# Feed-forward of an adaLN block: pair 0 by eight plain products, mixing moved behind pairs 0 and 1, down weights split once

**Profiler page.** How to read it: one execution, slowest core, us unless ns; L and a number is a source line. 1 busy time by engine, 2 the same in 40 slices (tenths; PEclk the granted TensorE clock), 3 DMA queues, 4 the chain that set the end, 5 groups by cost and what they waited for, 6 DMA issues and landing times.

```text
span 1710.9 us, 18372 instructions
## 1 busy us (share of the span) xinstructions
PE 1389.5 (81%) x6482; PEld 1112.2 (65%) x6482; DVE 943.1 (55%) x1448; ACT 618.0 (36%) x1003; POOL 893.2 (52%) x867
## 2 busy tenths in 40 slices
PE   8899999955746658548977999887889898899963
PEld 4677777744535546437856778766768786788742
DVE  6677777652134434425645577554666565567660
ACT  5466666623232232222422433322334232342420
POOL 2777777754535564452447553345754334541444
PEclk9999999987877878869998999998899999999986
DMA  6334444376765654576356564735765564444212
GB/s 236 119 101 135 138 137 135 109 245 223 237 219 186 192 177 141 157 224 232 138 172 195 184 219 146 283 126 176 229 218 167 202 252 135 155 153 152 71 49 80
DMA packets 195036, 292.87 MB, mean 171 GB/s; under 512 B 10628, under 2 KB 154500, under 8 KB 180108
## 3 DMA queue, kind: packets, MB, share of 16 engines
q1 hardware_dynamic: 172492, 145.06, 27.5%
q0 software_dynamic: 22464, 146.81, 24.4%
HBM read 207.93 MB, written 83.90 MB: 171 GB/s over the span
## 4 chain that ended last, share of the span: by engine, by line
PE 52%; POOL 16%; DMA 13%; issue 6%; DVE 5%; ACT 5%; SPq 2%; POOLq 0%; ACTq 0%; DVEq 0%
PE bank L1354 17%; PE bank L1355 16%; PE bank L1356 16%; DMA wmix_scratch<-mix 4%; POOL hs_lo L571 3%; POOL mix L502 3%; DMA x_piece<-x_scratch 3%; DMA mix<-in_w_down_dram 2%; POOL y L583 2%; DMA mix<-in_w_gu_dram 1%; POOL banks_r L526 1%; SPq L351 1%; ACT mix_hi L755 1%; POOL wd_lo L498 1%; PE bank L1425 1%
## 5 line engine op out<-in xcount | busy, mean ns | idle before, releaser
L1354 PE MATMUL bank<-acts,ring 128*128 128x512 f32 x896 | 366.2, 409 | 137.1 <-ACT keep_u L827 81.3
L1355 PE MATMUL bank<-acts,ring 128*128 128x512 f32 x896 | 362.6, 405 | 0.0
L1356 PE MATMUL bank<-acts,ring 128*128 128x512 f32 x896 | 362.3, 404 | 0.0
L1354 PE MATMUL bank<-wd_hi,hs_hi 128*128 128x512 f32 x512 | 219.0, 428 | 132.7 <-POOL hs_lo L571 111.7
L571 POOL TENSOR_TENSOR hs_lo<-hidden,hs_hi 128x512 fp32r<-128x512 f32 x128 | 182.8, 1446 | 266.0 <-ACT hs_hi L854 265.9
L1354 PEld LDWEIGHTS bank<-acts,ring 128*128 128x128 f32 x896 | 177.4, 198 | 183.6 <-issue 138.9
L1354 PEld LDWEIGHTS bank<-wd_hi,hs_hi 128*128 128x128 f32 x512 | 104.3, 204 | 170.7 <-POOL hs_lo L571 99.6
L1355 PE MATMUL bank<-wd_lo,hs_hi 128*128 128x512 f32 x512 | 213.7, 417 | 0.0
L1356 PE MATMUL bank<-wd_hi,hs_lo 128*128 128x512 f32 x512 | 211.8, 414 | 0.0
L498 POOL TENSOR_TENSOR wd_lo<-mix,wd_hi 128x1024 fp32r<-128x1024 f32 x32 | 78.2, 2446 | 250.4 <-ACT wd_hi L748 250.4
L1355 PEld LDWEIGHTS bank<-acts,ring 128*128 128x128 f32 x896 | 177.3, 198 | 37.3
(11 more groups left out here) (139 smaller groups left out, 2533.9 us busy)
## 6 DMA issues: line engine op xcount, KB each, us to landing
ring<-wmix_scratch POOLq DMA_DIRECT2D x64, 1024.0 KB, 8.3
ring<-wmix_scratch POOLq DMA_DIRECT2D x64, 768.0 KB, 5.6
acts<-amix_scratch POOLq DMA_DIRECT2D x28, 1024.0 KB, 8.9
mix<-in_w_down_dram SPq DMA_DIRECT2D x32, 512.0 KB, 4.8
wmix_scratch<-mix_hi SPq DMA_DIRECT2D x32, 448.0 KB, 3.3
wmix_scratch<-mix SPq DMA_DIRECT2D x32, 448.0 KB, 4.3
amix_scratch<-mix_hi SPq DMA_DIRECT2D x32, 448.0 KB, 3.3
amix_scratch<-mix SPq DMA_DIRECT2D x32, 448.0 KB, 4.3
```

The costliest lines, as they stand in the source:

```text
L1354: nc.tensor.matmul(out_, stat[0], mov[0], start=start, stop=False, skip_group_check=resumed)
L1355: nc.tensor.matmul(out_, stat[0], mov[1], start=False, stop=False, skip_group_check=resumed)
L1356: return nc.tensor.matmul(out_, stat[1], mov[0], start=False, stop=stop, skip_group_check=resumed)
```

**Old kernel.**

- median of 3 runs: 1712.47 us (1711.41 to 1713.39)
- profiled execution: 1712.72 us, its span 1710.9 us
- PE / PEld busy: 1389.5 us (81%) / 1112.2 us (65%)
- DVE / ACT / POOL busy: 943.1 (55%) / 618.0 (36%) / 893.2 us (52%)
- chain that ended last: PE 52%, POOL 16%, DMA 13%, issue 6%, DVE 5%, ACT 5%
- DMA: 292.87 MB in 195036 packets, mean 171 GB/s

**Reference program.**

```python
def reference(x, Wq, Wo, bank_weights, memories, memory_norms, w_gate, w_up, w_down, c, wmod):   # L0_... inputs
    mod = (_silu(c) @ wmod).reshape(c.shape[0], 6, 1, -1)
    sa, ca, ga, sb, cb, gb = (mod[:, 0], mod[:, 1], mod[:, 2], mod[:, 3], mod[:, 4], mod[:, 5])
    ga = (2 * (ga >= 0) - 1) * jnp.maximum(jnp.abs(ga), 0.25)
    gb = (2 * (gb >= 0) - 1) * jnp.maximum(jnp.abs(gb), 0.25)
    h = _layernorm(x) * (1 + ca) + sa                       # x: (4, 1024, 512) float32
    # attention read-out: q = h @ Wq.T, sigma_q = elu(q) + 1, four memory banks
    #   a = sigma_q @ memories / clip(sigma_q @ memory_norms), mixed by softmax(bank_weights)
    x = x + ga * (combined @ Wo.T)
    h = _layernorm(x) * (1 + cb) + sb
    # feed-forward: w_gate, w_up (512, 2048), w_down (2048, 512)
    g = _silu(h @ w_gate) * (h @ w_up)
    g_sparse = _sparsify_2to4(g)       # of each 4 neighbours the 2 largest in size are kept
    return x + gb * (g_sparse @ w_down)
```

**Modification.**

- Pair 0 is computed by the eight plain products of a unit (four accumulated pairs of products, 12 matmuls each), from blocks that were only split, not mixed. Three pairs of PSUM banks rotate over its (unit, side) steps. Pairs 1 to 3 keep the seven products.
- All 16 units' weight blocks (32 rounds), the h2 blocks of pair 0 (8) and w_down of chunks 0 and 1 (8) are split, six rounds per tile, in the first part, through a ring of six raw and three high buffers.
- The mixing rounds of pair 1's activations, of all weights, and the splits of w_down's chunks 2 and 3 run during pairs 0 and 1, those of pairs 2 and 3 later; a round is combined in one unit step and split and stored in the next (ring of three).
- w_down's split halves are kept in DRAM, and each chunk loads both (2 MB) with one transfer.
- `hidden` has five and six slots per side in place of eight, x1_piece and the x1 load are doubled, y blocks are finished a little later, and in the last item the high and low parts go to free places in `acts`, with VectorE finishing the last tile from x1 blocks loaded ahead.

```diff
-ACT_STEP = 5
+MIX_RING = 3
+SPLIT_RING = 6
+SLOTS_OF = (5, 6)
...
+    wmix_dram = nc.dram_tensor("wmix_scratch", (UNITS, P, OPS + 1, 2, KH, P), F32, kind="Internal").ap()
+    wd_dram = nc.dram_tensor("wd_scratch", (CHUNKS, P, 2, J, D), F32, kind="Internal").ap()
...
+        others = weight_rounds(*range(UNITS)) + down_rounds(0, 1)
+        firsts = [("B", kk, q) for kk in range(KH) for q in range(S)]
+        SPLITS = []
+        for t in range(NT):
+            here = firsts[2 * t - 6:2 * t - 4] if 3 <= t < 7 else []
+            take = PER_TILE - len(here)
+            SPLITS += others[:min(3, take)] + here + others[min(3, take):take]
+            others = others[take:]
...
+        ROUNDS, AT_STEP = [], {}
+        weights_left, downs_left = weight_rounds(*range(UNITS)), down_rounds(2, 3)
+        acts_left = {p: act_rounds(p) for p in range(1, NP)}
+        TAKE = {0: [(0, 2, 0)] * 4 + [(1, 0, 1)] * 8 + [(2, 0, 0)] * 4,
+                1: [(2, 0, 0)] * 8 + [(0, 2, 0)] * 4,
+                2: [(0, 0, 0)] * 2 + [(0, 1, 0)] * 8}
+        for n in range(UNITS * NP):
+            p, u = divmod(n, UNITS)
+            w, a, d = (TAKE.get(p, []) + [(0, 0, 0)] * UNITS)[u]
+            here = weights_left[:w] + (acts_left[p + 1][:a] if a else []) + downs_left[:d]
+            weights_left, downs_left = weights_left[w:], downs_left[d:]
+            if a:
+                acts_left[p + 1] = acts_left[p + 1][a:]
+            AT_STEP[n] = list(range(len(ROUNDS), len(ROUNDS) + len(here)))
+            ROUNDS += here
...
+        def split_of(m, side, j):
+            if m < ITEMS - 1:
+                return hs_hi[:, j], hs_lo[:, j]
+            o = (P1, P5)[side]
+            return acts[:, o, j // KH, j % KH], acts[:, o + 1, j // KH, j % KH]
+        def plain_bank(u, side, which):
+            return bank[2 * ((SIDES * u + side) % 3) + which][:]
...
+            for t in range(NT):
                 ra = PER_TILE * t
-                if ROUNDS[ra][:2] == ("A", 0):
-                    sp.wait_ge(h2_out, 16 * SIDES)
-                mix_load(ra)
-                mix_load(ra + 1)
-                store_x1(t - 1)
-                mix_store(ra)
-                if t + 2 < NT:
+                if t > 0:
+                    split_store_low(ra - 1)
+                for r in range(ra, ra + 3):
+                    split_store_high(r)
+                if t > 0:
+                    store_x1(t - 1)
+                split_store_low(ra)
+                split_store_low(ra + 1)
+                if t > 0 and t + 2 < NT:
                     sp.wait_ge(xn2_done, 4 * t)
                     sp.wait_ge(x1_out, 16 * t)
                     sp.dma_start(xr[place(t + 2)][:], x_t[t + 2]).then_inc(x_in[place(t + 2)], 16)
-                mix_store(ra + 1)
-                store_h2(t - 1)
-            t = NT - 1
-            ra = PER_TILE * t
-            mix_load(ra)
-            mix_load(ra + 1)
-            store_x1(t - 1)
-            mix_store(ra)
-            mix_load(ra + 2)
-            mix_store(ra + 1)
-            mix_load(ra + 3)
-            mix_store(ra + 2)
-            store_h2(t - 1)
-            mix_load(ra + 4)
-            mix_store(ra + 3)
+                for r in range(ra + 3, ra + 6):
+                    split_store_high(r)
+                if t > 0:
+                    store_h2(t - 1)
+                for r in range(ra + 2, ra + 5):
+                    split_store_low(r)
+            split_store_low(len(SPLITS) - 1)
+            stored(sp, len(SPLITS) - 1)
+            mix_load(0)
+            mix_load(1)
...
+            def split_low(r):
+                pool.wait_ge(split_hi_done, r + 1)
+                nc.gpsimd.tensor_tensor(split_raw(r).bitcast(F32R), split_raw(r), split_high(r).bitcast(F32),
+                                        ALU.subtract).then_inc(split_lo_done, 1)
...
+            def load_plain(u, first=False):
+                if first:
+                    stored(pool, SPLITS.index(("W", u, KH - 1)))
+                for i, ops in ((0, slice(0, 2)), (2, slice(OPS - 1, OPS + 1))):
+                    nc.gpsimd.dma_start(ring[:, u % 2, i:i + 2], wmix_dram[u, :, ops].bitcast(F32R)).then_inc(plain_in[u % 2], 16)
...
+            def load_down(m):
+                if m < 2:
+                    stored(pool, SPLITS.index(("D", m, J - 1)))
+                elif m < CHUNKS:
+                    mixed(pool, ("D", m))
+                if m > 0:
+                    pool.wait_ge(down_done, 2 * S * m)
+                nc.gpsimd.dma_start(wd[:], wd_dram[m % CHUNKS].bitcast(F32R)).then_inc(wd_in, 16)
...
+                    if s == 1:
+                        split_low(ra)
+                        split_low(ra + 1)
                     if not last and s in (1, 2):
                         h1_low(t + 1, (2 * s - 2, 2 * s - 1))
-                    if last:
-                        mix_comb(ra + s)
-                        if s > 0:
-                            mix_low(ra + s - 1)
-                        if s == 0:
-                            pool.wait_ge(q_done, 4 * NT)
-                            pool.wait_ge(sigma_done, 4 * NT)
-                            for o in range(OPS):
-                                load_act(0, o)
-                        if s == 3:
+                    if last and s == 0:
+                        pool.wait_ge(q_done, 4 * NT)
+                        for o in range(2):
+                            load_act(0, o)
+                        pool.wait_ge(xn2_done, 4 * t - 4)
+                        pool.wait_ge(x1_out, 16 * t - 16)
+                        load_plain(0, first=True)
+                        for o in range(2, S):
+                            load_act(0, o)
+                    if s == 3:
+                        for r in range(ra + 2, ra + 5):
+                            split_low(r)
+                        if last:
                             pool.wait_ge(xn2_done, 4 * t)
                             pool.wait_ge(x1_out, 16 * t)
-                            for unit in range(2):
-                                for g in range(2):
-                                    load_unit(unit, g, first=True)
-                    elif s % 2 == 0:
-                        mix_comb(ra + s // 2)
-                    else:
-                        mix_low(ra + s // 2)
+                            load_plain(1, first=True)
                 if not last:
                     sigma_low(t + 1)
+                split_low(ra + 5)
...
+            def items_and_rounds(p, u):
+                n = UNITS * p + u
+                c, j = divmod(u, J)
+                m, cp = CHUNKS * p + c - 1, (c - 1) % CHUNKS
+                side, jj = divmod(j, 2)
+                for r in before(n):
+                    mix_low(r)
+                if m >= 0 and j == 0:
+                    load_down(m)
+                if m >= 0:
+                    hs_low(m, cp, side, 2 * jj)
+                    hs_low(m, cp, side, 2 * jj + 1)
+                for block_ in FINISH.get(u, ()) if p else ():
+                    finish(p - 1, block_)
+                for r in AT_STEP[n]:
+                    mix_comb(r)
+            def plain_pair():
+                for u in range(UNITS):
+                    items_and_rounds(0, u)
+                    if u == UNITS - 2:
+                        for o in (P7, P3, P4):
+                            load_act(1, o)
+                    if u == UNITS - 1:
+                        pool.wait_ge(plain_up, SIDES * u + 1)
+                        load_act(1, P1)
+                        load_act(1, P2)
+                    pool.wait_ge(plain_up, SIDES * u + 2)
+                    if u == UNITS - 1:
+                        load_act(1, P5)
+                        load_act(1, P6)
+                    if u + 2 < UNITS:
+                        load_plain(u + 2, first=True)
+                    else:
+                        for g in range(2):
+                            load_unit(u + 2 - UNITS, g, first=True)
...
                         transposed()
+                        for r in range(ra, ra + 3):
+                            split_hi(r)
...
+            def silu_plain(u, side):
+                act.wait_ge(plain_gate, SIDES * u + side + 1)
+                if u > 0:
+                    act.wait_ge(h_done[side], u)
+                nc.scalar.activation(keep_p1[:, side], plain_bank(u, side, 0), ACT.Silu).then_inc(plain_silu, 1)
...
+            def plain_pair():
+                for u in range(UNITS):
+                    c, j = divmod(u, J)
+                    rounds = before(u)
+                    for r in rounds[:1]:
+                        mix_high(r)
+                    silu_plain(u, 0)
+                    if u == 0:
+                        ln_sqrt(NT - 1, 1)
+                    for r in rounds[1:]:
+                        mix_high(r)
+                    if c > 0 and j % 2 == 1:
+                        hs_high(c - 1, c - 1, j // 2, 2)
```

(175 more changed lines are left out.)

497 lines of the change are left out of this document (280 added, 217 removed).

**Effect.** New time over old: 0.869, so faster.

The kernel after takes 1488.1 us (1485.2 to 1491.1), the one before 1712.7 us: ratio 0.869, 95% interval 0.867 to 0.871. Its profiled execution has a span of 1489.3 us. The forecast was 1530 us, range 1475 to 1600.

The account below looks back on a forecast made before the run. The feed-forward was taken to be bound by TensorE interrupted by waits, not by one engine. Terms: 1712 + 12 - 15 - 112 - 5 - 17 - 22 - 25 = 1528, given as 1530 us, range 1475 to 1600.

Parts of the forecast that it names:

- Pair 0, forecast -112: Feed-forward pair 0: 240 us of matmuls plus 35 us for activation rounds, so 275 against 387 us, -112.
- The first stage, forecast -3 us: Everything up to the first feed-forward product: +12 us for the tiles and -15 us for the earlier start.
- The tiles were to grow by 1.5 us each, +12 in all: Tiles before the feed-forward: six splits each in place of two rounds, about 1.5 us per tile, +12.
- The start was to come 15 us sooner: Start of the feed-forward products: about 15 us sooner, with pair 0's activations halved and their loads issued earlier.
- Pairs 1 and 2, forecast -5 and -17: No w_down split ahead of hs_lo; pair 1 gets 16 weight rounds and more traffic: -5 us, pair 2 -17.
- Pair 3 and the end, forecast -47: Pair 3 loses the w_down split, -22 us; the end loses serial x1 loads and gets hs_lo earlier, -25.
- The strongest way to the other side: Small packets and SyncE's queue add 15 us per tile (+120), pairs 0 and 1 unchanged: 1760 us; slower given 0.04.

**Why the prediction was right in direction and range, and 42 us too high.**

**Main cause of the outcome: in pair 0, the feed-forward of the first two tiles, the mixing rounds no longer stand between a product and the copy it waits for.** A mixing round adds and subtracts blocks on GpSimd, splits them on ScalarE and GpSimd, and stores them. The old kernel with the 30 mixing rounds of pair 0 left out took 1556 us in place of 1714, and its pair 0 228 us in place of 387. So they cost 159 us there, of which 121 are time that TensorE stood idle and 38 come from the same matmuls being busy longer at a lower clock (0.81 in place of 0.97). The new kernel still does 24 mixing rounds and 8 small w_down splits in pair 0, and there all of them together cost 30 us: 283 us with them, 253 without.

The forecast named this mechanism (ScalarE's copies of finished banks stand behind rounds, in program order), and the trace shows one such wait of 15.0 us in full. The Trainium skill, in "PSUM — Partial Sum Buffer", section "Engine vs sequencer instructions", says that the queues of ScalarE, VectorE and GpSimd are strict first in, first out; the trace agrees, with the copy at 514.9 us behind two rounds although its bank was complete at 500.7. Traffic is not the cause by itself: pair 0 moved 191 GB/s before and moves 228 after.

What is not shown is why the rounds are so cheap now. Plain products need nothing mixed, and their banks rotate in three pairs; no run has one without the other. Doing a round's combining one step ahead of its split is not the reason: with each round done inside one step, pair 0 took 275 us, no longer than with the skew.

**Pair 0, forecast -112, measured -104.** The forecast gave the new pair 240 us of bare matmuls and 35 us more for two activation rounds per unit in its first four units; it took 283 us. The size was close, the reason only in part: of TensorE's waits there 10.2 us come at the end, ahead of pair 1's first product, 9.4 are for weight transfers and 5.4 for hs_lo, the low part of the hidden values that GpSimd makes. None is for ScalarE's copies. The plain form itself saves no time: with no rounds at all the old form took 228.0 us and the new one 252.9, its window holding 167 recorded matmuls more (1113 against 946), which are 38 us at 0.227 us each; 96 of them are the eighth products.

Two readings behind the forecast were off. It laid 37 us of hs_lo waits in the old pair 0 to the w_down split; with only the mixing rounds left out these waits were gone, with every w_down split still in place. And it counted a 33 us wait at the start among the 387 us of pair 0, while this wait ends at 401.9 us, where pair 0 begins.

**The first stage, forecast -3 us, measured -45: the step that failed.** It had two terms.

- The tiles were to grow by 1.5 us each, +12 in all, for six splits in place of two rounds. They shrank from 41.9 to 40.65 us, and the last tile's product with wo came 9.5 us sooner (345.1 in place of 354.6 us). The forecast counted work and did not look at where it stood. Before, a mixing split of 2.1 us lay on GpSimd between h_lo (the low part of the first norm's output) and the sums over the memory banks, and ScalarE did its part ahead of that output; the change moved both to other places in the tile. With the middle splits of each tile put back in the old places, three high parts on ScalarE and two low parts on GpSimd, a tile took 46.0 us. So six splits with the middle ones in the old places would have cost about 4 us a tile, more than was forecast, and the new places gave back over 5. How these divide between the two engines was not tried.
- The start was to come 15 us sooner. The 33 us wait ahead of the first product was read as a wait for activations. The trace shows another. GpSimd, in the kernel before, issued the activation loads at 352 us, but the first weight loads only at 396.6, since two rounds of the last tile stood ahead of them, waiting 14.2 and 2.9 us for transfers.

The lines of the kernel before, GpSimd and then TensorE, and under them those of the kernel after:

```profile
352.24 3.90 POOL L514 DMA_DIRECT2D acts<-amix_scratch  x7 [0.15 <-issue]
...
382.09 0.45 POOL L478 TENSOR_TENSOR mix<-mix 128x128 f32<-128x128 f32 x1 [14.21 <-DMA mix<-in_w_gu_dram]
...
392.72 0.45 POOL L478 TENSOR_TENSOR mix<-mix 128x128 f32<-128x128 f32 x1 [2.89 <-DMA mix<-in_w_gu_dram]
...
396.63 2.17 POOL L509 DMA_DIRECT2D ring<-wmix_scratch  x4
...
401.88 0.77 PE L1354 MATMUL bank<-acts,ring 128*128 128x512 f32 x1 [33.28 <-issue]
```

```profile
340.06 1.25 POOL L625 DMA_DIRECT2D acts<-amix_scratch  x2
341.30 1.07 POOL L611 DMA_DIRECT2D ring<-wmix_scratch  x2
...
356.57 0.48 PE L1561 MATMUL bank<-acts,ring 128*128 128x512 f32 x1
```

After the change the weights are asked for at 341.3 us and TensorE comes to the first product without a wait. From the last tile's product with wo to the first plain or mixed one it was 47.3 us before and is 11.5 us after, so 36 us and not 15. With the first weight load put back at the end of the last tile, and the activation loads left where they are, it was 23.0 us: 11.5 us of the 36 are shown to be the place of this load. The other 24 are laid to the rounds ahead of it by the trace alone, which was not tried by itself. The forecast had the activations halved, from seven blocks to four of one megabyte; no run shows what that was worth.

**Pairs 1 and 2, forecast -5 and -17, measured -4.5 and -22.2.** The figure for pair 1 came out by luck. About 66 matmuls that the old kernel did behind pair 1's first product now lie in pair 0. They are 15 us at 0.227 us each, and the forecast counted them twice, in the 240 us of pair 0 and in the 286 us that pair 1 started from. Against that, pair 1 was slower than forecast by as much: on equal work it lost about 10 us. It took over rounds, 24 mixing rounds in place of 8 and 8 w_down splits, and without any it takes 233 us in place of 281. The repeated split of w_down did cost its 18 us: without it in pairs 1 to 3 the old kernel's pairs 1 and 2 lost 18.3 and 18.8. But the forecast tied this to the hs_lo waits, and 13.0 of the 17.3 us of these stayed; 9.1 us of waits for ScalarE's copies went instead. What was not priced at all is the finishing of the residual: with the old grouping and one x1 block at a time the new kernel's pairs 1, 2 and 3 took 7, 11 and 15 us more.

**Pair 3 and the end, forecast -47, measured -45.5, with the shares wrong.** Pair 3 up to the last item fell by 14.5 us (276.4 to 261.9), and the end by 31.0 (74.6 to 43.6); forecast were -22 and -25. The w_down split was worth only 2.6 us in pair 3 and 3.6 at the end; the old finishing put back cost 15.4 in pair 3, all of the gain. The end was not taken apart by a run. In the traces TensorE's waits there fall from 27.2 us for hs_lo to 8.4 for the transfer of w_down and 1.6 for the low part, and the time behind the last matmul from 17 to 9 us.

The strongest way to the other side was that every tile grows by 15 us and pairs 0 and 1 keep their old times (1760 us). Its first half is real but small: with the middle splits in the old places a tile took 46.0 us, 4 more than in the old kernel. Pair 0 did not keep its time; pair 1 nearly did (281 us).

**What to carry to other kernels.**

Look at what stands ahead of a needed operation in its engine's queue: in one stage 159 of 387 us came from preparation rounds, each short, that waited for transfers and for each other in front of the copies TensorE needed. When work is added to a loop, its place can decide more than its amount: the same six splits gave tiles of 40.65 or 46.0 us, where two mixing rounds had given 41.9. And a long wait marked "issue" asks for a look at which load was issued last and what stood before it, not for an estimate from bytes.

**What was not expected of the hardware.**

- The waits cost twice. In the kernel before, the 946 recorded matmuls of pair 0 were busy 255.0 us at a mean granted clock of 0.81, without the rounds 216.9 us at 0.97. At the end of the kernel before, the matmuls behind a gap of 10.7 us ran at 0.50 (1.2 GHz) in the stretch 1647 to 1658 us and at 1.00 (2.4 GHz) in 1660 to 1665:

```profile
1647.00:1658.00 11.00, 9.38 (x20) 5.96 (x21) 10.83 (x12) 0.00 (x0) 6.52 (x4) 0.50 0.00 0
...
1660.00:1665.00 5.00, 5.00 (x23) 3.79 (x21) 2.81 (x4) 0.00 (x0) 2.67 (x2) 1.00 0.45 98
```

The Trainium skill, "TensorE: Matmul & The Clock Gate", section "What's actually happening", has the same two levels, the lower one behind idle time; the trace agrees.

- More traffic did no harm to the tiles: between 60 and 345 us the kernel after moved 182 GB/s where the one before moved 121, and its tiles were shorter.
